# LSTM attention step: the context in two pieces of 128 columns, ScalarE copies the first, VectorE the second

### Which function is being tuned?

```python
for t in range(512):
    i, f, g, o = split(x[t] @ W_x + attn @ W_attn + hid @ W_hid + b)      # [4, 256] each
    cell = sigmoid(f) * cell + sigmoid(i) * tanh(g)
    hid  = sigmoid(o) * tanh(cell)
    scores = einsum("bh,bsh->bs", hid, keys)              # keys: the context times W_q
    alpha  = softmax(scores)                              # over 512 positions
    ctx    = einsum("bs,bsd->bd", alpha, values)          # [4, 256], values: the context times W_out's part
    attn   = tanh(ctx + hid @ W_out_h)                    # goes into the next step's gates
```

### Which lines change?

The third piece is gone: the context is cut in two pieces of 128 columns. ScalarE copies the first, VectorE the second. TensorE's loop over the pieces has two turns instead of three; ahead of `turn(1)` only `context(0, 0)` is issued, behind it `context(0, 1)`.

```diff
-            HALF_P = P // 2
             ctx_bank = [q.ps(f"lstm_ctx{o}_ps", [P, NB]) for o in range(KC + 1)]
-            ctx_cols = [slice(0, P), slice(P, P + HALF_P), slice(P + HALF_P, DIM)]
+            ctx_cols = [slice(0, P), slice(P, DIM)]
             ctx_ps = [ctx_bank[n][:, 0:c.stop - c.start] for n, c in enumerate(ctx_cols)]
             PIECES = len(ctx_cols)
...
                     pe.wait_ge(out_row_ready[0], t + 1)
                     select(0)
                     half_hid(1, 1)
-                    pe.wait_ge(out_row_ready[1], 2 * t + 2)
+                    pe.wait_ge(out_row_ready[1], t + 1)
                     select(1)
...
                     act.wait_ge(ctx_ready[0], t + 1)
                     act.copy(out_row[:, 0:P], ctx_ps[0]).then_inc(out_row_ready[0], 1)
-                    act.wait_ge(ctx_ready[1], t + 1)
-                    act.copy(out_row[:, ctx_cols[1]], ctx_ps[1]).then_inc(out_row_ready[1], 1)
                     act.wait_ge(attn_kept, t + 1)
...
-                    dve.wait_ge(ctx_ready[2], t + 1)
-                    dve.tensor_copy(out_row[:, ctx_cols[2]], ctx_ps[2]).then_inc(out_row_ready[1], 1)
+                    dve.wait_ge(ctx_ready[1], t + 1)
+                    dve.tensor_copy(out_row[:, ctx_cols[1]], ctx_ps[1]).then_inc(out_row_ready[1], 1)
```

### What does the profiler show before the change?

One profiled execution on the slowest core, in us unless ns is written; L12 is line 12 of the kernel. 1 busy time (PEld: TensorE's weight loads), 2 busy tenths in 40 slices (PEclk: granted clock), 3 DMA queues, 4 the chain that ended last, 5 costly groups with the idle time before them and its releaser, 6 DMA issues. The chain is left out here.

```text
span 5698.2 us, 474379 instructions
## 1 busy us (share of the span) xinstructions
PE 5170.7 (91%) x214184; PEld 4093.5 (72%) x214184; DVE 3385.5 (59%) x15403; ACT 1942.1 (34%) x7968; POOL 340.9 (6%) x795
## 2 busy tenths in 40 slices
PE   9899999999999999999999999998688879796989
PEld 4788888888888888888888888887434334443433
DVE  5455555555555555555555555554798999999941
ACT  2244444344444443444444434442212222222221
POOL 0000000000000000000000000000111111111100
PEclk9999999999999999999999999999899889897999
DMA  2000000000000000000000000002111101010111
GB/s 97 38 2 2 2 2 2 2 2 2 2 2 2 2 2 2 2 2 2 2 2 2 2 2 2 2 2 76 56 52 39 41 17 56 26 58 23 51 39 57
DMA packets 60806, 111.58 MB, mean 20 GB/s; under 512 B 18308, under 2 KB 28452, under 8 KB 60204
## 3 DMA queue, kind: packets, MB, share of 16 engines
q1 hardware_dynamic: 59276, 109.42, 6.3%
q10 hardware_dynamic: 1440, 1.06, 0.1%
HBM read 99.92 MB, written 10.52 MB: 19 GB/s over the span
## 5 line engine op out<-in xcount | busy, mean ns | idle before, releaser
L868 PE MATMUL lstm_part_ps<-lstm_keys,lstm_hid 128*8 128x64 f32 x65536 | 1041.8, 219 | 200.2 <-DVE lstm_hid L1039 200.2
L868 PEld LDWEIGHTS lstm_part_ps<-lstm_keys,lstm_hid 128*8 128x8 f32 x65536 | 920.1, 90 | 342.3 <-DVE lstm_hid L1039 313.5
L891 PE MATMUL lstm_ctx_ps<-lstm_values,lstm_alpha 128*8 128x128 f32 (+1 forms) x49152 | 1029.1, 237 | 0.0
L891 PEld LDWEIGHTS lstm_ctx_ps<-lstm_values,lstm_alpha 128*8 128x8 f32 x49152 | 919.1, 90 | 23.5
L1061 DVE TENSOR_REDUCE lstm_neg_max<-lstm_part_ps 128x1 f32<-128x64 f32 x1024 | 230.0, 225 | 729.0 <-PE lstm_part_ps L868 729.0
L1021 DVE STREAM_TRANSPOSE lstm_gates<-lstm_half_ps 128x96 f32<-128x96 f32 x1026 | 290.2, 283 | 588.6 <-PE lstm_half_ps L826 564.3
L826 PE MATMUL lstm_half_ps<-lstm_w_hid,lstm_hid 128*25 128x96 f32 x16384 | 578.9, 248 | 1.2 <-issue 1.2
L1000 ACT ACTIVATE lstm_expo<-lstm_part_ps,lstm_neg_max 128x64 f32<-128x64 f32 x1024 | 320.8, 313 | 621.1 <-DVE lstm_neg_max L1061 621.1
L826 PE MATMUL lstm_half_ps<-lstm_w_attn,lstm_attn 128*25 128x96 f32 x16448 | 437.0, 246 | 0.0
L989 ACT ACTIVATE lstm_cell<-lstm_gates 128x12 f32<-128x12 f32 x1024 | 225.3, 220 | 431.1 <-DVE lstm_gates L1021 431.1
L2115 ACT ACTIVATE mix_gated<-mix_gate_ps 128x512 f32<-128x512 f32 (+1 forms) x192 | 107.8, 561 | 743.3 <-PE mix_gate_ps L1842 738.4
(11 more groups left out here) (333 smaller groups left out, 8485.7 us busy)
## 6 DMA issues: line engine op xcount, KB each, us to landing
mix_ring<-in_sm_chunks SPq DMA_DIRECT2D x112, 384.0 KB, 3.1
mix_ring<-in_mix_chunks SPq DMA_DIRECT2D x80, 384.0 KB, 3.1
lstm_xg<-xg_rows SPq DMA_DIRECT2D x514, 12.0 KB
lstm_xg<-xg_rows SPq DMA_DIRECT2D x513, 4.0 KB
xg_rows<-rec_lam SPq DMA_DIRECT2D x16, 512.0 KB, 2.6
xT<-in_xT SPq DMA_DIRECT2D x4, 512.0 KB, 9.3
ctxT<-in_ctxT SPq DMA_DIRECT2D x1, 2048.0 KB, 14.5
out_xT<-xT SPq DMA_DIRECT2D x4, 512.0 KB, 3.9
```

Of the source, the lines that this page charges most:

```text
L868: mm = pe.matmul(part_rows(score_ps[part], b), hid[:, k, lo:lo + SPACE], keys[:, k, b * SRC + c * SUB:b * SRC + (c + 1) * SUB], start=(n = ...
L891: mm = pe.matmul(part_rows(ctx_ps[n], b), alpha[:, b, c, SPACE - 1 - 2 * c:2 * SPACE - 1 - 2 * c], values[:, b * SC + c, ctx_cols[n]], sta ...
```

### What were the times without the change?

| what | value |
|---|---|
| median of three executions | 5704.32 us |
| the profiled execution's own time | 5699.97 us |
| its span | 5698.2 us |
| mean granted TensorE clock | 0.965 |
| busy: PE / PEld / DVE / ACT | 91% / 72% / 59% / 34% |
| `select(1)` starts, from the first step to the last | 198.9 to 3908.2 us, 512 steps, 7.26 us each |
| ScalarE's copy of 128 columns (L1008), mean | 265 ns |
| ScalarE's copy of 64 columns (L1010), mean | 212 ns |
| VectorE's copy of 64 columns (L1087), mean | 225 ns |
| `select(1)`'s weight loads (L909), idle before, 1000 to 3000 us | 4.2 us in 275 steps |

### What did the forecast say?

TensorE's order and the copy that `select(1)` awaits were taken to bound the kernel. Per step 0.055 + 0.09 = 0.14 us, less a little for the tanh: 0.13 times 512 is 67 us, giving 5771 us, range 5728 to 5798.

### Faster or slower?

The kernel now needs 1.3% more time.

The changed kernel is slower: 5774.82 us, median of four runs (5770.22 to 5780.45), against 5702.55 us for the kernel before on the same chip, a ratio of 1.0127 with a 95% interval of 1.0109 to 1.0144. That is 72.3 us, or 0.141 us in each of the 512 steps.

A forecast was written before the change was run, and what follows sets the result against it.

The forecast's parts named there:

- TensorE saves little by issuing wide instead of narrow: In TensorE's context matmuls: a wide one costs nearly two narrow ones, so 32 fewer save some 0.035 us a step.
- The wait ahead of the turn of the second half stands empty, and the contexts end 0.04 to 0.075 us later: Before `turn(1)`, about 0.07 us lie idle awaiting the second exponential; the contexts end 0.04 to 0.075 us later.
- The longer last matmul delays the copy by 0.04 us: At the contexts' end: the last matmul lasts 273 instead of 219 ns, delaying VectorE's copy start by some 0.04 us.
- The copy is 0.06 us longer, and the selection behind it had no slack: Before `select(1)`: VectorE's doubled copy takes about 0.06 us more, where there was hardly any idle time before.
- Everything behind shifts with it: After `select(1)`: everything shifts with TensorE's idle time of some 0.09 us, as TensorE's queue sets the gates.
- ScalarE's saved copy wasn't on the path: In ScalarE's context copies: the one saved wasn't on the path to `select(1)`; no gain was counted.
- Less a little for a second tanh that no longer queues: At the second tanh: it no longer queues, so a little comes off 0.14 us a step, leaving 0.13.
- The other side: Hidden copy slack before `select(1)` and an earlier turn leave only TensorE's 0.035 us saving: 5686 us; faster has chance 0.08.

### Why was the prediction right?

The main cause: the change took work from a place where it was nearly free. In each step TensorE has to wait for ScalarE's second exponential before it can turn that part into weights. Eight 64-column context instructions filled that wait in the kernel before, and with the pieces recut they run behind it. On top of that, VectorE alone now copies the last 128 columns, of which ScalarE and VectorE copied 64 each, directly ahead of TensorE's second selection (`select(1)`), which had no slack. Putting a 64-column half of the first chunk back ahead of the wait, and nothing else, made the changed kernel 49 us faster (5725.58 against 5774.82 us). Halving VectorE's copy alone, the other half left out, made it 34 us faster (5740.59 us), and both together 84 us (5690.73 us). The account of the measured 72 us is 49 for the emptied wait, plus 35 for the wider copy, less 11 for the fewer instructions.

- **TensorE saves little by issuing wide instead of narrow.** The forecast was 0.035 us a step for 32 instructions fewer. With the wait filled again and the copy narrow, 24 instructions fewer a step gave 11 us (5 to 15 us by the interval), 0.021 us a step; three quarters of 0.035 are 0.026. Right.
- **The wait ahead of the turn of the second half stands empty, and the contexts end 0.04 to 0.075 us later.** The forecast put the emptied time at 0.07 us. By matmul starts it is 0.08 us: the eight context instructions ahead of the turn are issued in 0.22 us, and the turn's matmuls start at 0.30 us after the first of them (at 0.34 us in the kernel before, so the turn moved up by 0.04 us, forecast 0.03). The first matmul behind the contexts starts 1.90 us after the first context matmul, against 1.83 before: the contexts end 0.07 us later. That is right, at the upper end of the forecast, of which the sum took 0.055.
- **The longer last matmul delays the copy by 0.04 us.** This term failed. The last matmul lasts 273 ns instead of 219 in the rows, but VectorE's copy starts 0.26 us behind the first matmul that follows the contexts, against 0.25 us before, so the delay is 0.01 us. The idle time ahead of the second selection came out near the forecast 0.09 us, at 0.083, but with the new order and a copy of 64 columns it was 0.015 us again, as in the kernel before: it is the copy's width alone. That kernel lost 39 us against the one before, 0.076 us a step, where 0.055 and 0.04 make 0.095. That the later end of the contexts came out above 0.055 made up for most of it in the sum, and that is luck.
- **The copy is 0.06 us longer, and the selection behind it had no slack.** The copy takes 292 ns instead of 225, so 0.067 us. The kernel before with only the copy made wide lost 30.6 us, 0.060 us a step; the idle time of the weight loads ahead of the selection rose from 15 to 82 ns. The forecast took the extra from ScalarE's copies, 265 against 212 ns for 64 more columns, or 0.83 ns a column, but VectorE needs (292 - 225) / 64 = 1.05 ns. So the price taken from the other engine, 53 ns, was 14 ns too small, and rounding it up to 0.06 hid half of that. The Trainium skill, "PSUM — Partial Sum Buffer", section "Specifications (TRN2)", gives 1.04 ns per element for VectorE outside its 2x mode and 0.83 for a ScalarE copy, both beside writes of narrow elements to PSUM; the traces of these float32 copies out of PSUM agree, with 1.05 and 0.83.
- **Everything behind shifts with it.** From the first context load to that of the second selection 0.14 us were added (2.50 against 2.36 us), and the whole step grew by 72.3 / 512 = 0.141 us. Nothing was made up later.
- **ScalarE's saved copy wasn't on the path.** ScalarE lost 79 us of busy time and the kernel got slower. In the kernel before with ScalarE's second copy gone and only VectorE's made wide, VectorE's copy started 2.08 us after the first context load, as with ScalarE's copy in place. Right.
- **"Less a little for a second tanh that no longer queues".** This term failed. The two tanhs turn the selections' results into `attn`, which the next gates need. The second did stop queueing: it starts 0.21 us after the first instead of 0.16. But the gates' weight loads follow the second selection's by 0.41 us in the kernel after and by 0.40 before, which fits a TensorE whose own queue sets them. The forecast took 0.01 us a step off for it, 5 us; without it the sum would have been 0.14 times 512 = 72 us, which is what was measured.
- **The other side.** The way to a faster kernel needed hidden slack ahead of the second selection and a turn that moves up with the shorter queue. The turn's loads come 0.29 us after the first context load in both kernels, as the exponential sets them, and its matmuls moved up by only 0.04 us, which left 0.08 us empty. There was no slack either: the wide copy by itself cost 0.060 of its 0.067 us.

The Trainium skill, "Perfetto Trace Analysis", section "Optimizing Scalar/DVE Operations", says of these two engines: "If Scalar/Vector aren't saturated, but are causing bubbles on other engines, breaking up instructions may allow work to be completed sooner." This case is that rule run backwards, and it agrees: VectorE is busy for 59% of the span and ScalarE for 34%, and joining two copies of 64 columns into one, with TensorE's work left as it was, cost 31 us.

### What carries over to other kernels?

Look at what is issued ahead of each of an engine's waits: as far as work fits into the wait it is nearly free there, and behind the wait it costs almost its full length (here 0.096 us a step for instructions that take 0.11 us). So recutting pieces can cost more by moving work across a wait than it saves in instructions. Before two copies are merged, see whether the consumer already waits for them; if it does, two engines that have time, with half the width each, can be better than one, as here. Price the width by rows of the engine that will do the copy. To see how long TensorE has nothing to do, compare the starts of its matmuls, and not only those of its weight loads.

### What did the runs show of the hardware that was not expected?

- Float32 matmuls with 8 stationary columns, spread over four groups of output partitions, cost almost in proportion to their width. TensorE's own lines of one step of the kernel after are these (start, duration, operation):

```profile
2003.70 1.71 PE L890 MATMUL lstm_ctx_ps<-lstm_values,lstm_alpha 128*8 128x128 f32 x56
2005.22 0.51 PE L825 MATMUL lstm_half_ps<-lstm_w_hid,lstm_hid 128*25 128x96 f32 x16
```

  From 2003.70 to 2005.22, 56 instructions of 128 columns start, one every 27 ns; the score matmuls of 64 columns start every 13.8 ns (128 weight loads in 1.85 us, less the last one's 0.09). Joining two narrow ones into a wide one gave 11 us over 24 times 512 pairs, 0.9 ns for each pair.
- The weight loads run further ahead of wide matmuls than of narrow ones. The first load behind the contexts comes 0.05 us before its matmul in the kernel before, whose last contexts are 64 columns wide, and 0.10 us before it in the changed kernel, whose last ones are 128 wide. From that load to the copy that waits for the last context result it is 0.30 us in the kernel before and 0.36 us in the changed kernel and in the three kernels built from it (with the narrow copy, with 64 columns put back ahead of the wait, and with both). The end of the weight loads is therefore not the end of the results: the loads behind the contexts moved by 0.02 us (1.80 against 1.78 us after the first context load), where the matmuls moved by 0.07 and the copy by 0.08.
- An idle time of 0.176 us in the weight loads was worth only 0.096 us when work was put into it. The matmul starts explain most of the difference. In the kernel with eight 64-column instructions put back ahead of the wait, the first of these starts 0.22 us after the first context matmul, behind the eight wide ones; in the changed kernel nothing starts between these eight and the turn's matmuls at 0.30 us. So TensorE's own gap is 0.08 us, though the profile puts no idle time there, as the durations of the matmuls cover it.
